# Pairwise bilinear products: sums made from halves of 64 rows, into two PSUM banks

**Profile.** The page is one execution under the profiler, slowest core; times in us unless marked ns, Lnnn a source line. Parts: engine busy times, 40 slices in busy tenths (PEclk is TensorE's granted clock), DMA queues, the critical chain, the costliest instruction groups (busy, mean ns, idle before and its releaser), DMA issues.

```text
span 875.1 us, 17104 instructions
## 1 busy us (share of the span) xinstructions
PE 868.2 (99%) x4488; PEld 325.5 (37%) x4488; DVE 837.6 (96%) x745; ACT 712.7 (81%) x5250; POOL 759.0 (87%) x328
## 2 busy tenths in 40 slices
PE   8999999999999999999999999999999999999998
PEld 4333333333333333333333333333333333333332
DVE  7999999999999999999999999999999999999997
ACT  2898998987389899888648989888855998998985
POOL 5999897979889898897989989888889898987887
PEclk9999999999999999999999999999999999999999
DMA  9744463468344445347825544433783554343501
GB/s 351 293 168 138 150 208 109 163 207 314 126 156 169 151 169 175 131 134 247 296 99 185 185 151 151 159 133 134 272 280 112 173 186 158 131 150 132 185 35 51
DMA packets 69649, 151.33 MB, mean 173 GB/s; under 512 B 12848, under 2 KB 13104, under 8 KB 69552
## 3 DMA queue, kind: packets, MB, share of 16 engines
q1 hardware_dynamic: 51264, 126.11, 42.0%
q10 hardware_dynamic: 18288, 24.13, 7.6%
HBM read 126.62 MB, written 23.59 MB: 172 GB/s over the span
## 4 chain that ended last, share of the span: by engine, by line
PE 96%; DMA 1%; POOL 1%; SPq 1%; POOLq 0%; issue 0%; DVE 0%; ACT 0%; DVEq 0%
PE ps L263 62%; PE ps L297 18%; PE ps L274 16%; DMA moving<-xv 1%; POOL low L394 1%; SPq L465 0%; POOLq L159 0%; DVE high L349 0%; SPq L490 0%; SPq L510 0%; SPq L476 0%; ACT o_blk L409 0%; SPq L501 0%; SPq L483 0%; SPq L526 0%
## 5 line engine op out<-in xcount | busy, mean ns | idle before, releaser
L394 POOL TENSOR_TENSOR low<-low,high 128x1024 f32<-128x1024 f32 x280 | 658.3, 2370 | 110.7 <-DVE high L349 110.5
L422 ACT ACTIVATE bprod<-bprod 128x64 f32<-128x64 f32 x2560 | 613.1, 242 | 40.8 <-ACT o_blk L409 28.6
L263 PE MATMUL ps<-moving,wT 64*128 64x512 f32 x2480 | 585.3, 600 | 2.0 <-DMA moving<-xv 1.4
L422 ACT ACTIVATION_READ_ACCUMULATOR bprod<-bprod 128x1 f32 x2560 | 481.8, 188 | 0.0
L349 DVE TENSOR_TENSOR low<-ps,mult 128x1024 f32<-128x1024 f32 x280 | 340.4, 1216 | 15.7 <-PE ps L263 15.7
L263 PEld LDWEIGHTS ps<-moving,wT 64*128 64x128 f32 x2480 | 228.0, 186 | 340.0 <-issue 201.1
L349 DVE TENSOR_TENSOR high<-ps,mult 128x1024 f32<-128x1024 f32 x280 | 340.3, 1216 | 7.3 <-PE ps L263 7.3
L349 DVE TENSOR_TENSOR bprod<-ps,x_nat 128x1024 f32<-128x1024 f32 x160 | 194.5, 1216 | 7.7 <-PE ps L274 7.4
L274 PE MATMUL ps<-wB,moving 64*128 64x512 f32 x640 | 167.1, 598 | 0.2
L297 PE MATMUL ps<-low,pick 128*32 128x512 f32 x1360 | 164.3, 598 | 0.6 <-POOL low L394 0.5
L409 ACT ACTIVATE o_blk<-ps 128x512 f32<-128x512 f32 x85 | 50.3, 592 | 88.4 <-PE ps L297 85.8
(11 more groups left out here) (6 smaller groups left out, 0.6 us busy)
## 6 DMA issues: line engine op xcount, KB each, us to landing
wT<-w SPq DMA_DIRECT2D x123, 320.0 KB, 4.1
xo<-xd SPq DMA_DIRECT2D x60, 512.0 KB, 5.8
out<-o_blk ACTq DMA_DIRECT2D x85, 256.0 KB, 2.1
moving<-xv SPq DMA_DIRECT2D x79, 256.0 KB, 5.5
mult<-xm SPq DMA_DIRECT2D x35, 512.0 KB, 6.4
wB<-wb SPq DMA_DIRECT2D x40, 256.0 KB, 2.7
x_nat<-xn SPq DMA_DIRECT2D x16, 256.0 KB, 5.4
out_b<-b_out ACTq DMA_DIRECT2D x40, 32.0 KB, 1.5
```

The costliest lines, as they stand in the source:

```text
L263: mm = pe.matmul(ps_slot(v)[:, u, :], wT[rows, g % WSLOTS, n % GROUP * P:n % GROUP * P + P], moving_of(ch, pairs[u])[rows, :], start=True, ...
L394: pool.tensor_tensor(low_of(j), low_of(j), high[:, FOLDS[j] % HIGH, :, :], ALU.add).then_inc(fold_ready, 1)
L422: act.activation(products, products, ACT.Copy, accum_out=b_out[:, n % 2, b, e:e + 1]).then_inc(reduced, 1)
```

**Old kernel.**

- time, median of 3 runs: 877.13 us (876.93 to 877.56)
- the profiled execution: time, span: 876.89 us, 875.1 us
- PE busy: 868.2 us (99%) x4488
- DVE busy: 837.6 us (96%) x745
- ACT busy: 712.7 us (81%) x5250
- POOL busy: 759.0 us (87%) x328
- DVE: start of the first and of the last product: 5.6 us, 868.3 us
- ACT: spill of 128x1024 from PSUM: 1010 ns, x44
- granted TensorE clock, whole span: 1.00
- HBM read, written: 126.62 MB, 23.59 MB

**Task.**

```python
n = inputs.shape[1]                      # inputs: (2048, 40, 64) f32
rowidx, colidx = _pair_indices(n)        # all i < j of 40: 780 pairs
p = inputs[:, rowidx]
q = inputs[:, colidx]
out = jnp.einsum('bie,fie,bif->bi', p, param, q)   # param: (64, 780, 64) f32
return out[:, None, :]
```

**Modification.** A matmul of the sums is cut into two, of the upper and the lower 64 rows, each with 32 columns of the array: a group has 16 matmuls instead of eight. The halves go to the two banks of the group's position. The weights `pick4` and `pick2` are set so that each half has its own output rows; eviction, buffer and store have 1024 columns instead of 512 (of the 32 rows that a matmul writes, four carry results instead of eight), and the host picks the results from the new places. Nothing is added across the halves: each output lies in one of them.

```diff
@@ -174,7 +174,7 @@
         bprod = sb("bprod", [P, BPROD, 2, CH])
         b_out = sb("b_out", [P, 2, NB, 16])
         spill = sb("spill", [P, SPILL, 2, CH])
-        o_blk = sb("o_blk", [P, OUTS, CH])
+        o_blk = sb("o_blk", [P, OUTS, 2, CH])
         zeros = sb("zeros", [P, P])
         pick4 = sb("pick4", [P, 64])
         pick2 = sb("pick2", [P, 64])
@@ -219,7 +219,7 @@
             return ps[:, SLOT_AT[v] % RING, :, :]
 
         def ps_sums(g):
-            return ps[:, SUMS_AT[g] % RING, 0, :]
+            return ps[:, SUMS_AT[g] % RING, :, :]
 
         def wb_no(ch, pair):
             return ch * len(BATCH_PAIRS) + BATCH_PAIRS.index(pair)
@@ -294,8 +294,10 @@
                     pick = pick4 if KIND[j] == "fold" else pick2
                     for u in range(2):
                         q = 2 * (i % 2) + u
-                        mm = pe.matmul(ps_sums(g)[32 * q:32 * q + 32, :], pick[:, 32 - 4 * s:64 - 4 * s], low_of(j)[:, u, :],
-                                       start=s == 0, stop=s == TILES // 2 - 1)
+                        for h in range(2):
+                            rows = slice(64 * h, 64 * h + 64)
+                            mm = pe.matmul(ps_sums(g)[32 * q:32 * q + 32, h, :], pick[rows, 32 - 2 * s:64 - 2 * s],
+                                           low_of(j)[rows, u, :], start=s == 0, stop=s == TILES // 2 - 1)
                 mm.then_inc(sums_done, 1)
 
             def wait_moving(ch, pair):
@@ -333,9 +335,9 @@
             dve.memset(pick2[:, :], 0.0).then_inc(const_zero, 1)
             dve.wait_ge(const_zero, 2)
             for r in range(4):
-                dve.memset(pick4[32 * r:32 * r + 32, 32 + r:33 + r], 1.0).then_inc(const_ready, 1)
+                dve.memset(pick4[32 * r:32 * r + 32, 32 + r % 2:33 + r % 2], 1.0).then_inc(const_ready, 1)
             for t in range(2):
-                dve.memset(pick2[64 * t:64 * t + 64, 32 + t:33 + t], 1.0).then_inc(const_ready, 1)
+                dve.memset(pick2[64 * t:64 * t + 64, 32:33], 1.0).then_inc(const_ready, 1)
 
             def twice(row):
                 return row.unsqueeze(1).broadcast_to([P, 2, CH])
@@ -406,9 +408,9 @@
                 act.wait_ge(sums_done, g + 1)
                 if g >= OUTS:
                     act.wait_ge(stored[g % OUTS], 16 * (g // OUTS))
-                act.activation(o_blk[:, g % OUTS, :], ps_sums(g), ACT.Copy).then_inc(sums_out, 1)
+                act.activation(o_blk[:, g % OUTS, :, :], ps_sums(g), ACT.Copy).then_inc(sums_out, 1)
                 act.wait_ge(sums_out, g + 1)
-                act.dma_start(out[g], o_blk[:, g % OUTS, :]).then_inc(stored[g % OUTS], 16)
+                act.dma_start(out[g], o_blk[:, g % OUTS, :, :]).then_inc(stored[g % OUTS], 16)
 
             def reduce_edge(i, e):
 
...
-    out_ap = nc.dram_tensor("out", (NGROUPS, P, CH), F32, kind="ExternalOutput").ap()
+    out_ap = nc.dram_tensor("out", (NGROUPS, P, 2, CH), F32, kind="ExternalOutput").ap()
...
-    got = np.asarray(r.results[0]["out"]).reshape(NGROUPS, 2, 2, 8, 4, CH)
+    got = np.asarray(r.results[0]["out"]).reshape(NGROUPS, 2, 2, 16, 2, 2, CH)
```

More of the change, by code:

```diff
@@ L585 @@
         for u in range(2):
+            size = len(edges_of(tile, u)) // 2
             for r8, edge in enumerate(edges_of(tile, u)):
@@ L591 @@
                     g, i = divmod(PLACE[j], TILES)
-                    y[ch * CH:(ch + 1) * CH, 0, edge_no(*edge)] = got[g, i % 2, u, i // 2, r8]
+                    y[ch * CH:(ch + 1) * CH, 0, edge_no(*edge)] = got[g, i % 2, u, i // 2, r8 % size, r8 // size]
     return y
```

**Forecast.** TensorE was taken to set the pace, VectorE close behind. Of 29 us lost around the sums, at most 26 could pass VectorE's idle time; about 60% of that, 15 us, gave 862 us, range 850 to 884.

**After the run.** The edit cost 0.57% of the run time.

| | before | after |
|---|---|---|
| time, median | 877.13 us (876.93 to 877.56) | 882.18 us (881.79 to 882.61) |
| ratio | | 1.0057 [1.0042, 1.0071] |
| span of the profiled execution | 875.1 us | 880.0 us |
| ACT busy | 712.7 us (81%) | 746.7 us (85%) |
| DVE busy | 837.6 us (96%) | 838.2 us (95%) |

The change made the kernel 5 us slower. First the lines after that answer to the earlier trace rows: the chain of waits around one group of sums (start us, us, what).

A forecast was written before the change was run, and what follows sets the result against it.

The forecast's parts named there:

- 0.34 us around each of the 85 groups: TensorE's predicted loss per group of sums and the return to slots, 0.14 + 0.20 us over two rounds at slot pace.
- the longer copy "should stay hidden": ScalarE's eviction grows from 592 to about 1010 ns, 36 us in all, claimed to cost no time.
- 2.5 us until its position is needed again: Slack claimed for ScalarE's longer eviction: the position is needed again only three slots later, over 2.5 us.
- if the array need not empty between two shapes with the same rows: Condition on TensorE between sums and slots, both of 64 rows: if it holds, much of the 29 us goes.
- 29 us to be won: TensorE's total loss around the sums: 0.34 us for each of 85 groups.
- the 60% that I had taken: Share of the at most 26 us expected to reach the end, 15 us, with four positions as the only slack.
- the 26 us that VectorE idles: Ceiling on the gain: VectorE idles 37.5 us over the span, some 11 of it at the two ends.
- Eight tiles of 64 rows by 32 columns do run side by side: On TensorE, a group's 16 matmuls would take two rounds, 1.72 us, if all eight tiles run together.
- The strongest way to the other side: Rival on TensorE: column changes empty the array too, 0.34 us stay, instructions add 0.05 us a group: 881 us; slower overall 0.35.

**Why the prediction was wrong.**

**The forecast.** I expected 862 us, 15 us faster, because the sums would take on the slots' shape of rows and TensorE would no longer lose 0.34 us around each of the 85 groups of sums. The kernel went from 877.13 to 882.18 us. So two things went wrong: the gain did not come, and a loss of 5 us came that I had put at nothing.

**The main cause of the loss: ScalarE's copies of 1024 columns.** With TensorE's old matmuls and only the wide copy and store put in, the kernel took 882.02 us beside 876.59, a loss of 5.4 us, as much as the whole change. With the wide copy and the narrow store it took 880.97 us, 4.4 us of it. The copy takes 1015 ns instead of 592, 36 us over 85 groups, on an engine whose mean was 81% but which is at 92 to 93% wherever the batch tiles' reductions are dense. There its queue reaches the copies late, and from then on TensorE, which uses four positions in PSUM in turn for slots and sums and so needs each again four places later, waits for it: its weight loads waited 18.2 us for copies of ScalarE instead of 2.1. VectorE, almost as long busy as TensorE, has little to catch up with. When the changed kernel was relieved of 160 of its 2560 reductions, about the 36 us that the copies had added, while the copies stayed 1024 columns wide, those waits fell to 3.4 us and the time to 879.43 beside 876.94: 2.5 us over the kernel before, which the longer groups of sums (1.6) and the longer end (1.0) account for.

**The step that failed here: the longer copy "should stay hidden".** I set the longer copy against 2.5 us until its position is needed again, as if it started when the sums are done. That holds only where ScalarE is waiting for them. Where it comes late, the lateness and the longer copy add up. Work of 0.36 us a group that ScalarE did after it had released the position cost 0.5 us in all, 0.37 us ahead of the release cost 2.3; 0.43 us after it cost 1.6, and the wide copy's 0.42 ahead of it 4.0, beside its 0.4 at the end. So it is the load and the later release together, in shares that the runs bound but don't fix.

**The step on which the gain hung: "if the array need not empty between two shapes with the same rows".** It does empty. The slot after a group took 1.06 us with halves of 64 rows as it had with 128, and its weights came only after 0.84 us without a load. With the new matmuls and the old narrow copy, which leaves out the second bank's sums, the kernel took 878.21 us beside 876.59: no gain, and 1.6 us lost, which 85 groups at 1.88 instead of 1.86 us account for (1.7 us). The Trainium skill says so on its page "TensorEngine Tiling (Array Packing)", under "Key Properties": changing the tiling mode, not just the tile, drains the engine, and its list under "Tiling Modes" has 64x128 and 64x32 as different configurations. The traces agree, 1.06 us instead of 0.86 at the way back.

**The term that was mis-sized: 29 us to be won.** When the sums were made in exactly the slots' shape, 64 rows by 128 columns in four matmuls, with three quarters of the products left out, the slot after a group fell to 0.86 us and the kernel to 866.72 us, 9.9 us less. Where nothing held a group back, the 0.34 us were right: a group and its next slot took 1.72 + 0.86 us, where the same group before took 1.85 + 1.06. But of the 83 groups that slots follow only 17 were so. At the other 66 the first weights waited for VectorE, whatever the shape, and the price at the way in lay beneath that wait: such a group with its next slot fell only from 2.92 to 2.76 or from 2.98 to 2.85 us, by 0.16 or 0.13. The group that I had read the 0.34 us from was one of these. By these figures I estimate that 17 x 0.33 + 66 x 0.15, about 15 us, was to be won and not 29; 9.9 of it reached the end. So even with the price of the shapes gone, the forecast of 862 us lay too low. That the share that reached the end, two thirds, is near the 60% that I had taken is luck: I had taken it of the 26 us that VectorE idles.

**What was right.** Eight tiles of 64 rows by 32 columns do run side by side: 16 matmuls in two rounds, 1.88 us. The strongest way to the other side, that the array empties for a change of columns too and the time is 881 us, is what happened on TensorE, and the time came out near it partly by luck: I had given the loss to twice the instructions, at 0.05 us a group, where the runs show 0.02, and the rest came from ScalarE. The end, which I had left out, costs 1.0 us: from the start of the last copy to the end of the span 4.10 us instead of 3.09, by the longer copy (0.42) and the larger store's later landing.

**What to carry to other kernels.**

A buffer held by a copy is released at the copying engine's lateness plus the copy's length, so a longer copy is to be judged in the stretch where that engine's queue is fullest, not by its mean busy share; here much the same work, 0.36 or 0.37 us a group, cost 0.5 us after the release and 2.3 ahead of it. Before paying for a change of shape on TensorE, find where the idle weight loads lie: here the full price, 0.34 us a group, showed only where no semaphore held the loads back, and 0.13 to 0.16 where one did; and only the very same shape of rows and columns gave it back. The Trainium skill's page "TensorEngine Tiling (Array Packing)", under "PSUM Bottleneck", warns that tiling speeds up TensorE but not the evacuation of PSUM; here the finer tiles sped up nothing and doubled the columns to evacuate, 1015 ns a copy instead of 592.

**What the runs showed that I had not expected.**

Twice as many matmuls on half the rows cost TensorE next to nothing: 32 records a group in 1.88 us where 16 took 1.86. The emptying of the array on the way back to the slots shows at every group looked at (1.06 us instead of 0.86), that on the way in only where nothing else holds the group back (1.85 us instead of 1.72): beneath a wait for VectorE none shows. And 0.07 us more work a group on ScalarE, 0.43 instead of 0.36 after the release, took the loss from 0.5 to 1.6 us, though with intervals that overlap.
